# A value tile's low part between four additions on VectorE, and two engines' shares of the last tiles exchanged

**Profile.** One profiled execution on the slowest core, in us unless ns is written; L12 is line 12 of the kernel. 1 busy time (PEld: TensorE's weight loads), 2 busy tenths in 40 slices (PEclk: granted clock), 3 DMA queues, 4 the chain that ended last, 5 costly groups with the idle time before them and its releaser, 6 DMA issues.

```text
span 323.0 us, 4987 instructions; the slowest of 8 cores (322.0 to 323.0 us)
## 1 busy us (share of the span) xinstructions
PE 312.2 (97%) x1812; PEld 298.3 (92%) x1812; DVE 229.4 (71%) x619; ACT 147.0 (46%) x275; POOL 143.4 (44%) x160
## 2 busy tenths in 40 slices
PE   7899999999999999999999999999999999999991
PEld 5799999999998999999989999799998999889991
DVE  4889794785968986999978866435454464668765
ACT  2665305637176733739043390523935247052541
POOL 3563021117410372946524463704894068174644
PEclk9999999999999999999999999999999999999997
DMA  6999620000560001001211000000000000002002
GB/s 185 316 245 326 209 73 0 2 0 3 146 73 2 0 10 67 0 2 47 86 42 49 2 0 0 2 0 0 2 23 3 2 0 2 0 1 99 0 0 98
DMA packets 11112, 17.10 MB, mean 53 GB/s; under 512 B 848, under 2 KB 9040, under 8 KB 11088
## 3 DMA queue, kind: packets, MB, share of 16 engines
q1 hardware_dynamic: 10656, 16.20, 17.8%
q10 hardware_dynamic: 432, 0.59, 0.6%
HBM read 15.21 MB, written 1.57 MB: 52 GB/s over the span
## 4 chain that ended last, share of the span: by engine, by line
PE 92%; DVE 3%; DMA 2%; POOL 1%; issue 1%; ACT 1%; DVEq 0%; SPq 0%; ACTq 0%
PE bank L489 78%; PE bank L591 2%; PE bank L530 2%; PE bank L529 2%; PE bank L518 2%; DMA x<-in_x 2%; PE bank L556 1%; PE bank L660 1%; POOL hs L1409 1%; DVE bank L982 1%; PE bank L687 0%; PE bank L496 0%; PE bank L500 0%; PE bank L689 0%; PE bank L497 0%
## 5 line engine op out<-in xcount | busy, mean ns | idle before, releaser
L489 PE MATMUL bank<-whi,hThi 128*128 128x384 f32 x192 | 65.1, 339 | 0.3 <-DVE vlo L901 0.3
L489 PE MATMUL bank<-whi,hTlo 128*128 128x384 f32 x192 | 64.5, 336 | 0.0
L489 PE MATMUL bank<-wlo,hThi 128*128 128x384 f32 x192 | 64.5, 336 | 0.0
L1354 POOL TENSOR_TENSOR wlo<-wraw,whi 128x1152 fp32r<-128x1152 f32 x12 | 32.0, 2676 | 20.6 <-ACT whi L716 20.6
L816 ACT ACTIVATE vhi<-bank 128x512 fp32r<-128x512 f32 x24 | 14.2, 594 | 51.1 <-PE bank L489 51.1
L489 PEld LDWEIGHTS bank<-whi,hThi 128*128 128x128 f32 x192 | 36.1, 188 | 1.2 <-DVE vlo L901 1.0
L489 PEld LDWEIGHTS bank<-wlo,hThi 128*128 128x128 f32 x192 | 36.1, 188 | 0.2
L489 PEld LDWEIGHTS bank<-whi,hTlo 128*128 128x128 f32 x192 | 36.1, 188 | 0.0
L1485 POOL TENSOR_TENSOR e<-e,lower 128x128 f32<-128x128 f32 x16 | 11.4, 714 | 42.7 <-DVE e L1253 28.5
L489 PE MATMUL bank<-hThi,wlo 128*128 128x512 f32 x72 | 28.4, 394 | 0.0
L489 PE MATMUL bank<-hThi,whi 128*128 128x512 f32 x72 | 28.4, 394 | 0.0
(11 more groups left out here) (189 smaller groups left out, 793.7 us busy)
## 6 DMA issues: line engine op xcount, KB each, us to landing
adjT<-in_adj_t SPq DMA_DIRECT2D x2, 1024.0 KB, 12.8
adj<-in_adj SPq DMA_DIRECT2D x2, 1024.0 KB, 16.4
out_dram<-x SPq DMA_DIRECT2D x7, 192.0 KB, 2.1
x<-in_x SPq DMA_DIRECT2D x6, 192.0 KB, 6.9
wraw<-in_L_gnn_Wl SPq DMA_DIRECT2D x2, 576.0 KB, 10.6
wraw<-in_L_gnn_Wr SPq DMA_DIRECT2D x2, 576.0 KB, 10.6
wraw<-in_L_gnn_Ws SPq DMA_DIRECT2D x2, 576.0 KB, 11.0
wraw<-in_L_gnn_W_left SPq DMA_DIRECT2D x2, 576.0 KB, 4.0
```

Source lines behind the costliest of these rows:

```text
L489: ins = pe.matmul(dst, a, c, start=(k == 0), stop=(k == last))
L1354: pool.tensor_tensor(wlo[:, slot(l, s)], wraw[:, k % RAW_SLOTS], whi[:, slot(l, s)].bitcast(F32), ALU.subtract).then_inc(w_split.sem, 1)
```

**Starting point.**

| what | value |
| --- | --- |
| time, median of 3 runs (lowest to highest) | 324.52 us (323.96 to 324.61) |
| the profiled execution: its own time | 324.73 us |
| the profiled execution: span of the slowest core | 323.0 us |
| spans of the eight cores | 322.0 to 323.0 us |
| TensorE busy (matmul) | 312.2 us, 97% |
| VectorE, ScalarE, GpSimd busy | 229.4, 147.0, 143.4 us |
| TensorE's share of the chain that ended last | 92% |

**Task.**

```python
h = relu(layernorm(x))                       # then layers 0 and 1:
u = h @ h.T / sqrt(384)
delta = softmax(u) * adj
attn = delta / (delta.sum(-1) + 1e-10)
ctx = (attn * upper) @ (h @ wl.T + bl) + diag(attn) * (h @ ws.T + bs) + (attn * lower) @ (h @ wr.T + br)
h = relu((ctx - mean) / sqrt(var + 1e-12) * g + beta)
x = x + h                                    # after layer 1
h = relu(layernorm(x))                       # then layers 2 and 3:
u = (h @ (h @ w_left.T).T) * triu(adj) + (h @ (h @ w_right.T).T) * triu(adj, 1).T   # over sqrt(384)
delta = exp(u) * adj
attention = delta / (delta.sum(-1) + 1e-10)
ctx = attention @ (h @ w_lin.T + b_lin)
h = relu((ctx - mean) / (std + 1e-3) * a + b)
x = x + h                                    # after layer 3: the output
```

**Change tried.** In section F of element 0, layer 1, the low part of value tile 4 (the step `i == NT`) is written after the additions to score tiles 0 and 1 and ahead of those to tiles 2 and 3; before, it followed all four. In the last section VectorE does the ReLU and the addition to x for tile 0 in place of tile 1, ahead of the gain of tile 2. ScalarE's ReLU and GpSimd's addition are those of tile 1 in place of tile 0, and GpSimd's comes after its affine step of tile 2. SyncE stores in the order 0, 3, 1 in place of 1, 0, 3.

```diff
@@ signals
-        resid_done = signal("resid_done", [... if (b, l, t) not in direct and (b, l, t) != (*LAST, 0)])
-        pool_resid_done = signal("pool_resid_done", [(*LAST, 0)])
-        last_relu_done = signal("last_relu_done", [(*LAST, 0)])
+        resid_done = signal("resid_done", [... if (b, l, t) not in direct and (b, l, t) != (*LAST, 1)])
+        pool_resid_done = signal("pool_resid_done", [(*LAST, 1)])
+        last_relu_done = signal("last_relu_done", [(*LAST, 1)])
@@ store (SyncE)
-                order = [1, 0, 3] if (b, LAYERS - 1) == LAST else TILES
+                order = [0, 3, 1] if (b, LAYERS - 1) == LAST else TILES
                 for t in order:
-                    if t == 0 and (b, LAYERS - 1) == LAST:
+                    if t == 1 and (b, LAYERS - 1) == LAST:
                         sp.wait_ge(pool_resid_done.sem, pool_resid_done.at((b, LAYERS - 1, t)))
@@ section K of the last layer (ScalarE)
                     last_squares(b, l, 2)
-                    last_relu(b, l, 0)
+                    last_relu(b, l, 1)
                     last_scaled(b, l, 2)
@@ last_tiles (VectorE)
                 last_den(b, l, 2)
+                residual(b, l, 0)
                 last_gain(b, l, 2)
-                residual(b, l, 1)
                 last_stats(b, l, 3)
@@ section F (VectorE)
                         if late and i == NT:
-                            for t in TILES:
-                                shift(b, l, t)
+                            shift(b, l, 0)
+                            shift(b, l, 1)
                         if i or not late:
                             value_lo(b, l, i)
+                        if late and i == NT:
+                            shift(b, l, 2)
+                            shift(b, l, 3)
@@ section K of the last layer (GpSimd)
                     root(b, l, [2])
-                    pool_residual(b, l, 0)
                     root(b, l, [3])
                     last_affine(b, l, 2)
+                    pool_residual(b, l, 1)
```

More of the change, by code:

```diff
@@ L337, in program @@
         affine_done = signal("affine_done", [(b, l, t) for b, l in ends for t in TILES if (b, l, t) not in direct])
-        resid_done = signal("resid_done", [(b, l, t) for b, l in ends for t in TILES if (b, l, t) not in direct and (b, l, t) != (*LAST, 0)])
-        pool_resid_done = signal("pool_resid_done", [(*LAST, 0)])
-        last_relu_done = signal("last_relu_done", [(*LAST, 0)])
+        resid_done = signal("resid_done", [(b, l, t) for b, l in ends for t in TILES if (b, l, t) not in direct and (b, l, t) != (*LAST, 1)])
+        pool_resid_done = signal("pool_resid_done", [(*LAST, 1)])
+        last_relu_done = signal("last_relu_done", [(*LAST, 1)])
         xstats_done = signal("xstats_done", X_TILES)
```

**Outcome.** Change in run time: +0.58%.

The kernel became slower: 326.49 us for 324.52 us (medians), a ratio of 1.0058, 95% interval 1.0047 to 1.0068. The forecast was 324.3 us, with a range up to 324.9. In a few executions of either kernel one die runs at a lower granted clock (one of the six of the kernel after: 364.18 us, at 0.82 to 0.83); the ratios leave these out, the medians do not.

A forecast was written before the change was run, and what follows sets the result against it. TensorE was taken to set the pace from section F to its last matmul. Minus 0.31 us there and plus 0 to 0.3 us in the last section made about 0.2 us less: 324.3 us, range 323.6 to 324.9.

The forecast's parts named there:

- TensorE's wait in section F goes and 0.31 us are saved: Section F: value tile 4's low part, written about 1.2 us sooner, ends TensorE's wait for a PSUM bank; minus 0.31 us.
- no new wait comes: After section F's move: additions 2 and 3 and their followers come 0.45 us later, but their banks are needed over 1 us later.
- VectorE is 0.2 us sooner through tile 3: Last section: tile 0's residual ahead of tile 2's gain frees VectorE in time for tile 3's statistics; 0.2 us sooner.
- a third store adds 0.55 us of transfer at the end: Kernel end: three stores leave together instead of two, starting 0.2 us sooner; net plus 0.2 to 0.4 us.
- The sum: Whole kernel: minus 0.31 us from section F and plus 0 to 0.3 from the last section, about 0.2 us faster.
- The strongest way to the other side: Stores queue in full and delayed additions hold TensorE up next section: plus 0.6 us, no gain, 325.1 us; slower given 0.1.

The follow-up runs named there:

- the last section alone: Only the exchange of tiles 0 and 1 in the last section and the store order, against the kernel before: 325.43 us, ratio 1.0025.

**Why the prediction was wrong.**

The forecast was 324.3 us, about 0.2 under the kernel before; measured were 326.49, 1.97 over it. The main cause is that VectorE and GpSimd block each other when VectorE reads two SBUF tiles while GpSimd works on SBUF tiles, and the change put GpSimd first in three places: that cost 1.09 us behind section F, and 0.5 and 0.2 us in the last section.

- That TensorE's wait in section F goes and 0.31 us are saved was right in kind, short in size. The stretch that held the wait became 0.58 us shorter. The 0.31 us were the idle time that the profile shows; by the starts of the matmuls the gap was 0.65 us where 0.175 is usual, and the next matmul started late too.

- That no new wait comes, since the PSUM banks of the later value tiles are asked for over 1 us later: this step failed first. The banks were no problem; the low parts of the attention matrix were, which VectorE writes at the end of the same chain, and which TensorE reads in the next product. VectorE's chain came 0.46 us later (it waited for ScalarE, whose exponentials had moved), while TensorE came 0.58 us sooner. With the low part moved and GpSimd held back so that nothing overlapped, TensorE still lost 0.46 of the 0.58 us there, and the kernel took 324.52 us, the same as before within the interval: the gain was eaten by the chain that paid for it.

- What the prediction did not ask at all: what else starts sooner when TensorE does. TensorE's earlier transposes let GpSimd begin a subtraction (a low part of the transposed h) 0.14 us ahead of VectorE's last one (a low part of the attention matrix), where it had begun 0.3 us behind. VectorE's then took 1.76 us for 0.68, and TensorE, which needs it, stood idle for 0.93 us. The move of the low part alone took 325.38 us; with GpSimd's subtraction held back behind VectorE's, 324.52 us, and the stretch in question fell from 13.43 to 12.34 us. The Trainium skill, page "SBUF — State Buffer", section "SBUF: two separate sides", calls the pair of ports that the two engines share "an exclusive lock, not a bandwidth split"; the trace agrees, since VectorE's step ended 0.55 us after GpSimd's, which is most of its own 0.68 us.

- That VectorE is 0.2 us sooner through tile 3 had the wrong sign: 0.57 us later up to the last store. The prediction took 0.55 us for the residual of tile 0 (its ReLU and addition to x), the length that a residual has when GpSimd is still. At its new place GpSimd has just begun the affine step of tile 1, and the residual took 1.36 us. Placed behind the gain of tile 2 it took 0.55 us again, and the last section alone fell from 325.43 to 325.00 us. Tile 3 was then indeed taken up 0.17 us sooner than in the kernel before, but the residual of tile 2, beside GpSimd's late addition, took 0.75 us for 0.55, and the last store left no sooner.

- That a third store adds 0.55 us of transfer at the end, of which VectorE gives 0.2 us back, so that 0.2 to 0.4 us are left: the store was near its size, as it took 2.91 us for 2.53 from ScalarE's store to the end. But the 0.2 us were not given back, and the last section as a whole came to 0.95 us more. With GpSimd's addition and its store brought forward, and the residual behind the gain, it took 2.44 us from ScalarE's store to the end, and the last section alone took 324.71 us beside 324.50 of the kernel before, a difference within the measurement's interval (ratio 0.9995 to 1.0015).

- The sum does not follow from its terms: it took 0 to 0.3 us for the last section, which had just been put at 0.2 to 0.4. With those the forecast would have been about 324.5 us, still 2 us short.

- The strongest way to the other side was put at 325.1 us, from stores that queue and additions that come late. Both happened, but they make only 0.46 + 0.38 us; the block by GpSimd was missing, and with it more than half of the loss.

What is not settled: from ScalarE's store to the end the cores of one execution differ by 0.25 to 0.4 us, about as much as the third store costs. The 0.38 us are a difference of means of eight cores; the kernels with two stores at the end have 2.44 to 2.61 us there, those with three 2.87 to 2.92. How the 0.38 us divide between the transfer and GpSimd's later end no run shows.

**What to carry to other kernels.**

Before an instruction with two SBUF operands is moved on VectorE, or GpSimd is made to start sooner, look at what the other of the two runs at that time: the price is not a share but the rest of the other's whole instruction. A wait removed on the bound engine moves everything it triggers forward, and what it needs does not come sooner by itself; so find the tightest thing the next section reads, not only the resource that the wait was for. Stores that end together share the throughput, so work that can be finished early should leave early.

**What the runs showed of the hardware.**

A 0.14 us lead of GpSimd was enough to add 1.08 us to a VectorE subtraction of 128x512, with 0.55 us left after GpSimd's end; for 128x384 (the residual of tile 0) 0.41 us were left. The ends of GpSimd's instructions are rough in the profile, and so are these two figures; the lengths of VectorE's steps do not hang on them. Size does not protect: a VectorE step on one element per partition took 0.52 us for 0.17 and ended with GpSimd's addition. An operand in PSUM does: beside the same addition of GpSimd, VectorE's ReLU and addition of 128x384 took 0.77 us for 0.55 with both operands in SBUF, and 0.56 us, its length with GpSimd still, with one in PSUM. And a short stall of TensorE costs more than the idle time shown: 0.31 us of idle were 0.58 us of the stretch, and gaps of 0.46 us together were not listed as waits at all.
